# Quantised attention: roundings moved between engines, constant products added, and the experts' first products moved forward

## What was changed

The list of steps in which ScalarE rounds is now every third step and, besides, each step at which a piece occupies VectorE. From step 80 on TensorE adds one product of constants after each step (two in the drain), into a bank that nothing reads. The first three w1 products of F are issued within the drain of D (steps 131, 133 and 136), and the waits of TensorE and ScalarE for piece P are dropped or put later.

```diff
-ACT_ROUNDS = 3
+WARM_FROM = 80
+DRAIN_AT = (131, 133, 136)
...
+VECTOR_STEPS = {"Q": 1, "K": 1, "V": 1, "P": 3, "scores": 2, "probs": 2, "out": 3, "gate": 3, "rank0": 1, "rank1": 1,
+                "rank2": 1, "gate2": 3}
+ACT_ROUNDS = sorted(set(range(0, 2 * UNITS, 3)) |
+                    {i + k for i, ps in PIECES["D"].items() for p in ps for k in range(VECTOR_STEPS.get(p[2], 0))
+                     if i + k < 2 * UNITS})
+ACT_ROUNDS_TO = [sum(a <= i for a in ACT_ROUNDS) for i in range(2 * UNITS)]
...
-            by_act = j // ACT_ROUNDS + 1
-            return (rs["d_yv"], j + 1 - by_act) if j % ACT_ROUNDS else (rs["d_ya"], by_act)
+            by_act = ACT_ROUNDS_TO[j]
+            return (rs["d_ya"], by_act) if j in ACT_ROUNDS else (rs["d_yv"], j + 1 - by_act)
...
+                    def widen(i):
+
+                        (e, s), f = GROUPS[i // FT1], i % FT1
...
+                        mm(score[i % 3][:], wh, xTh[:, s, :], start=True, stop=False)
+                        mm(score[i % 3][:], wh, xTl[:, s, :], start=False, stop=False)
+                        mm(score[i % 3][:], wl, xTh[:, s, :], start=False, stop=True).then_inc(rs["f_h"], 1)
...
+                        if i in DRAIN_AT:
+                            n = DRAIN_AT.index(i)
+                            pe.wait_ge(*rounded(rs, 2 * UNITS - 1 - (2 * UNITS - 1 - n) % 3))
+                            widen(n)
                         pieces("D", i)
-
-
-                    pe.wait_ge(rs["piece_free"], NTH["D", SLOTS - 1, "P"] + 1)
...
+                        if i >= WARM_FROM:
+                            keep_warm(1 if i < 2 * UNITS else 2, 4)
+
+
                     for i in range(STEPS["F"]):
-                        if i < NF:
...
+                        if len(DRAIN_AT) <= i < NF:
+                            widen(i)
...
-                        if i < 2 * UNITS and i % ACT_ROUNDS == 0:
+                        if i in ACT_ROUNDS:
...
                     av(gelu_first[:], neghalf[:, 0:1], ACT.Gelu)
-                    act.wait_ge(rs["piece_free"], NTH["D", SLOTS - 1, "P"] + 1)
                     for i in range(STEPS["F"]):
...
+                        if i == 0:
+                            act.wait_ge(rs["piece_free"], NTH["D", SLOTS - 1, "P"] + 1)
...
-                        if i < 2 * UNITS and i % ACT_ROUNDS:
+                        if i < 2 * UNITS and i not in ACT_ROUNDS:
```

More of the change, by code:

```diff
@@ L855, in _ @@
                         pieces("C", i)
+                    NF = E1 * SLOTS * FT1
+                    def widen(i):
+                        (e, s), f = GROUPS[i // FT1], i % FT1
+                        if f == 0 and s == 0:
+                            pe.wait_ge(rs["f_wlo"], 2 * e + 1)
+                        if f == 0 and e == 0:
+                            pe.wait_ge(rs["f_xl"], s + 1)
+                        if i >= 3:
+                            pe.wait_ge(rs["f_gelu"], i - 2)
+                        wh, wl = w1h[e % WRING][:, f * P:f * P + P], w1l[e % WRING][:, f * P:f * P + P]
+                        mm(score[i % 3][:], wh, xTh[:, s, :], start=True, stop=False)
+                        mm(score[i % 3][:], wh, xTl[:, s, :], start=False, stop=False)
+                        mm(score[i % 3][:], wl, xTh[:, s, :], start=False, stop=True).then_inc(rs["f_h"], 1)
                     pe.wait_ge(rs["c_yc"], SLOTS)
@@ L892, in _ @@
                             last.then_inc(rs["d_pv"], 1)
+                        if i in DRAIN_AT:
+                            n = DRAIN_AT.index(i)
+                            pe.wait_ge(*rounded(rs, 2 * UNITS - 1 - (2 * UNITS - 1 - n) % 3))
+                            widen(n)
                         pieces("D", i)
-                    pe.wait_ge(rs["piece_free"], NTH["D", SLOTS - 1, "P"] + 1)
-                    NF = E1 * SLOTS * FT1
+                        if i >= WARM_FROM:
+                            keep_warm(1 if i < 2 * UNITS else 2, 4)
                     for i in range(STEPS["F"]):
-                        if i < NF:
[L900 to L910, removed]
+                        if len(DRAIN_AT) <= i < NF:
+                            widen(i)
                         j = i - 3
```

## The program it belongs to

```python
x = x + L0_attn(layernorm(x)); x = x + L0_xattn(layernorm(x), ctx); x = x + L0_ffn(layernorm(x))
# D: quantised attention, 16 heads of 8
quantize = lambda t: clip(round(t * 16), -128, 127) / 16
xq = quantize(layernorm(x))
q, k, v = split(xq @ quantize(Wq).T, xq @ quantize(Wkv).T)
attn = softmax(quantize((quantize(q) @ quantize(k).T) * 8 ** -0.5))
z = quantize(attn) @ quantize(v)
x = x + quantize(z) @ quantize(Wproj).T + bproj
x = x + L1_xattn(ctx, layernorm(x))                       # E
# F: 16 experts, top 4 by gate
h = gelu(layernorm(x) @ w1[e].T + b1[e])                  # hidden of 512
x = x + sum over e of gate[e] * (h @ w2[e].T + b2[e])
```

## Baseline

| | |
|---|---|
| time, median of three (us) | 1481.67 (1479.32 to 1487.56) |
| profiled execution, its own time (us) | 1477.98 |
| its span (us) | 1476.3 |
| TensorE busy | 1280.0 us, 87% |
| VectorE busy | 1001.3 us, 68% |
| ScalarE busy | 769.5 us, 52% |
| GpSimd busy | 591.0 us, 40% |
| granted TensorE clock, mean | 0.941 |

### Its profile

One profiled execution on the slowest core, in us unless ns is written; L12 is line 12 of the kernel. 1 busy time (PEld: TensorE's weight loads), 2 busy tenths in 40 slices (PEclk: granted clock), 3 DMA queues, 4 the chain that ended last, 5 costly groups with the idle time before them and its releaser, 6 DMA issues.

```text
span 1476.3 us, 22128 instructions
## 1 busy us (share of the span) xinstructions
PE 1280.0 (87%) x6749; PEld 774.7 (52%) x6839; DVE 1001.3 (68%) x2571; ACT 769.5 (52%) x1521; POOL 591.0 (40%) x1007
## 2 busy tenths in 40 slices
PE   8999999996767678999988999999977765799998
PEld 3344566543334356777733445674433433567776
DVE  6666543557886757888866765445578776588887
ACT  1654334326776555566535543443287664556564
POOL 4223201116786443444432232010187764334444
PEclk9999999999998788999989999999989986889999
DMA  7000000000000010111000000000000000101110
GB/s 255 1 1 1 1 1 0 1 1 1 1 1 2 15 43 16 52 48 46 15 29 1 1 1 0 1 1 1 0 1 2 1 1 22 36 29 44 44 44 15
DMA packets 15848, 28.74 MB, mean 19 GB/s; under 512 B 1470, under 2 KB 6130, under 8 KB 15602
## 3 DMA queue, kind: packets, MB, share of 16 engines
q1 hardware_dynamic: 15730, 27.31, 5.7%
HBM read 26.26 MB, written 1.05 MB: 18 GB/s over the span
## 4 chain that ended last, share of the span: by engine, by line
PE 63%; DVE 12%; POOL 11%; issue 10%; ACT 3%; POOLq 0%; DVEq 0%; ACTq 0%
POOL shared_acf L1628 6%; PE low_banks L920 5%; PE low_banks L793 4%; PE low_banks L922 4%; PE low_banks L921 4%; PE bank L767 3%; PE low_banks L908 3%; PE low_banks L844 2%; PE low_banks L909 2%; PE low_banks L910 2%; PE bank L853 2%; PE bank L754 2%; PE bank L611 2%; PE low_banks L840 2%; PE low_banks L780 2%
## 5 line engine op out<-in xcount | busy, mean ns | idle before, releaser
L1659 POOL TENSOR_SCALAR hidden_r<-shared_bd 128x512 fp32r<-128x512 f32 x256 | 184.9, 723 | 228.4 <-ACT shared_bd L1125 202.2
L1503 DVE TENSOR_TENSOR hidden_r<-shared_bd,hidden_r 128x512 fp32r<-128x512 f32 x256 | 188.1, 749 | 60.2 <-POOL hidden_r L1659 60.1
L1628 POOL TENSOR_SCALAR shared_acf<-shared_acf,drin 128x512 bf16<-128x512 f32 x256 | 181.8, 710 | 85.9 <-DVE drin L1478 67.3
L1111 ACT ACTIVATE shared_acf<-shared_bd 128x512 f32<-128x512 int8 x256 | 160.0, 626 | 93.0 <-POOL shared_acf L1628 87.3
L876 PE MATMUL low_banks<-cb,shared_acf 128*128 128x128 bf16 x1024 | 110.1, 237 | 96.9 <-DVE shared_bd L1470 53.0
L1125 ACT ACTIVATE shared_bd<-low_banks,small 128x512 f32<-128x512 f32 x172 | 118.1, 688 | 124.9 <-DVE hidden_r L1503 87.0
L876 PEld LDWEIGHTS low_banks<-cb,shared_acf 128*128 128x128 bf16 x1024 | 75.6, 105 | 165.6 <-POOL shared_acf L1628 88.2
L1400 DVE CUSTOM_DVE_ANT_0 low_banks<-low_banks,cb 128x128 f32<-128x128 f32 (+3 forms) x256 | 118.9, 518 | 22.8 <-PE low_banks L714 22.4
L920 PE MATMUL low_banks<-hidden_r,weights_r 128*128 128x512 f32 x256 | 110.5, 432 | 17.4 <-DVE hidden_r L1503 16.6
L1470 DVE COPY shared_bd<-low_banks 128x512 bf16<-128x512 bf16 x256 | 105.7, 416 | 29.2 <-PE low_banks L876 28.0
L921 PE MATMUL low_banks<-hidden_r,weights_r 128*128 128x512 f32 x256 | 102.6, 401 | 0.0
(11 more groups left out here) (262 smaller groups left out, 3076.4 us busy)
## 6 DMA issues: line engine op xcount, KB each, us to landing
w1F<-in_f_w SPq DMA_DIRECT2D x32, 256.0 KB, 2.6
w2F<-in_f_w SPq DMA_DIRECT2D x32, 256.0 KB, 2.6
X<-in_x SPq DMA_DIRECT2D x4, 256.0 KB, 3.0
wBk<-in_b_wk SPq DMA_DIRECT2D x1, 1024.0 KB, 10.3
out<-shared_acf SPq DMA_DIRECT2D x4, 256.0 KB, 2.7
cf<-in_const_f SPq DMA_DIRECT2D x1, 968.0 KB, 12.7
cb<-in_const_b SPq DMA_DIRECT2D x1, 864.0 KB, 14.3
small<-in_w_small SPq DMA_DIRECT2D x1, 709.0 KB
```

Of the source, the lines that this page charges most:

```text
L1111: av(Ed[:, j % 4, :], y8[:, j % 4, :], ACT.Exp, scale=1.0 / GRID, accum_out=dsum[:, j % 4:j % 4 + 1]).then_inc(rs["d_exp"], 1)
L1503: v.tensor_tensor(hl[:, j % 3, :], hid1[:, j % 2, :], hh[:, j % 3, :], ALU.subtract) \
L1628: g.tensor_scalar(Pb[:, j % 4, :], Ed[:, j % 4, :], drin[:, j % 4:j % 4 + 1], 8.0, ALU.mult, ALU.add).then_inc(rs["d_p4"], 1)
L1659: g.tensor_scalar(hh[:, i % 3, :], hid1[:, i % 2, :], 1.0, 1.0, ALU.mult, ALU.mult).then_inc(rs["f_hi"], 1)
```

## Measured

The kernel now needs 0.59% more time.

The changed kernel takes 1490.35 us (median of eight, 1479.12 to 1492.44); the kernel before, run beside it, 1479.28 us (1475.23 to 1487.56). The ratio is 1.0059 with a 95% interval of 1.0036 to 1.0081: slower by some 9 us by the ratio, 11 by the medians. In a second comparison of the two it was 1487.08 against 1475.35 us, ratio 1.0068 (1.0042 to 1.0095).

The account below looks back on a forecast made before the run. No engine was taken as full; VectorE's in-order work and TensorE's clock end the waits in the quantised attention. Terms sum to minus 3.5 to 4.5 us a round, minus 8 in all, from 1481.7 to 1474 us, range 1462 to 1486.

Parts of the forecast that it names:

- three terms: Quantised attention, per round of two sequences: rounding, constant products, experts' first products; together minus 3.5 to minus 4.5 us a round.
- in otherwise mostly idle slots; I charge a fifth: Quantised attention: added constant products, 61 x 0.215 = 13 us of TensorE a round, charged at plus 2.5 us.
- links of the chain at full clock: Drain: four 128x512 products take 0.86 us at full clock, not 1.52; some four such links give minus 2.5 us.
- The rounding term: Quantised attention: 12 of 128 roundings move to ScalarE; VectorE loses 8.2 us, half counted, minus 4 us a round.
- The experts' first products: Drain: they gain nothing, as GpSimd normalises until 1252.7 us before the first GELU; cost about 0.5 us.
- The named way to slower: VectorE's waits stay; constant products ahead of scores and transposes put half of 13 us a round on the path; 1493 us; slower 0.18.

## Looking back

### Why the prediction was right or wrong

The forecast was 1474 us, 8 us faster, from three terms; the time was 1490.35 us, above the kernel before by 11 us in the medians and 9 by the ratio. The main cause is the constant products in the drain, 26 of 128x512 in each round, in a stretch where TensorE's queue comes close to setting the end. They cost 3.1 us a drain, 14.9 us against 11.8 and 11.7 without them, and without them the loss is gone. By the ratios that is some 10 us; the drains show 6.2 of it. "Drain" is here the stretch from a round's last score to piece P's add, "loop" the stretch ahead of it from the first z8 (the rounding of the first sequence's result) to the last score.

**The step that failed: "in otherwise mostly idle slots; I charge a fifth".** The forecast priced the constant products of a round as one lot, charged 2.5 us for them, and set against that 2.5 us for links of the chain at full clock. It also counted 61 of them; with two a step in the drain there are 74, 48 in the loop and 26 in the drain, or 15.9 us at its 0.215. In the loop a fifth was about right. In the drain it was not: the 26 products are 5.6 us and cost 3.1 of them. TensorE's transposes and products by V stand there in order, with no score left to wait for, and two constant products come after each of the 13 steps: of the 10.7 us from 1235.5 to 1246.2 us in the second round's chain of waits, 5.2 us are constant products and 2.2 us the experts' products. TensorE was busy 13.0 of 14.9 us; before, 6.5 of 10.4 and 8.6 of 13.1. Part of the 5.6 us fell into gaps that TensorE had there, which is why not all of it was paid. At the end TensorE has eight constant products to run before piece P, whose operand is ready about 1 us before they end: from the last z8 to P's add it took 1.6 us before and 2.7 after.

The runs bear it out. The kernel before with the drain's parts alone took 1486.85 us (ratio 1.0041, interval 1.0022 to 1.0060). The changed kernel without the constant products in the drain took 1479.64 us, ratio 0.9988 (0.9968 to 1.0008). With every constant product cut to 128 columns, at their number and places, it took 1479.08 us (0.9985, interval 0.9966 to 1.0004), but its drains of 13.7 and 14.0 us don't show that gain; there the clock fell to 0.88.

**The clock went with about the gain that was counted, but the drain's constant products didn't buy it.** Four products by V took 0.86 in place of 1.52 us. The Trainium skill, "TensorE: Matmul & The Clock Gate", Part 1, puts 512 columns at 426.7 ns from start to start at 1.2 GHz and 215.7 ns at 2.4; the traces agree (1.71 and 0.86 us for four). Without any added product the drain took 10.3 to 10.4 us at a granted clock of 1.00, 11.6 to 12.1 at 0.85 or 0.86, and 12.3 to 13.1 at 0.72 to 0.74. So with the full clock went 1.2 to 2.8 us, where 2.5 had been forecast. But the first round had 0.94 and 10.4 us before the change, as short as at 1.00, and the changed kernel without constant products in the drain has 1.00 in both drains. So the 26 products there are all cost.

**In the loop the constant products cost under a fifth of their time, near the forecast, and the drain gave part of it back.** One a step took the loop's clock from 0.87 to between 0.90 and 0.94, two to 0.96 and 0.98. With only the moved roundings the loop took 79.9 to 80.5 us; with one constant product a step besides, 81.2 to 83.2, some 1.8 us more on average, of the 10.3 us of 48 products. Loop and drain of both rounds took 184.6 us with the roundings alone in two traces, 185.3 and 186.8 with one product a step, 185.1 with two. In the chain of waits of the roundings alone, over the second round's loop, the largest share but "issue" (time for which the profile shows no wait) is one of GpSimd's scalings, and TensorE's two largest lines have under 6% together:

```profile
by line: issue 37.6%; POOL shared_acf L1647 28.9%; POOL shared_bd L1666 7.6%; POOL xn L1590 4.5%; PE bank L914 3.2%; DVE shared_bd L1489 2.6%; POOL rstd L1575 2.6%; PE low_banks L900 2.3%; DVE shared_bd L1502 1.5%; PE bank L661 1.4%; ACT sh
```

**The rounding term had the right sign; its size is not settled.** It was minus 4 us a round, half of VectorE's 8.2 us. The moved roundings alone were faster on both chips that ran them, by about 8 us on one (ratio 0.9943, interval 0.9919 to 0.9968), which is the size forecast, and 3 on the other (0.9978, interval 0.9957 to 0.9998). The traces show less than half of the forecast, 1.8 us a round: 184.6 against 188.2 us in both.

**The experts' first products gain nothing, as forecast, and cost more than was said.** GpSimd takes the first GELU at 1253.4 us where it took it at 1252.7: it still waits for piece P, the statistics and the normalising, 6.9 us from P's add in each round (6.5 and 7.0 before). Their cost, forecast at 0.5 us a drain, was 1.3 to 1.4 us where both drains ran at clock 1.00 (11.8 and 11.7 us with them, 10.4 without).

**The named way to slower** was the constant products on the path with half of their 13 us a round, at about 1493 us (twice 6.5 us on 1481.7 would be 1494.7). They came onto it in the drain, not ahead of the loop's scores as it was put, and with 3.1 us a round; that the figure lies near the time is luck.

**What stays open.** Against the roundings with the loop's constants, the drain's parts (constant and experts' products) cost 10 to 13 us by the times; the traces show 6 to 8 us of it in loop and drain. The rest stood, in one trace, in the untouched stages ahead of the second round's D (343.3 us at a clock of 0.95, against 336.7 at 0.98), and not in another (337.2 us at 0.97). Whether the drain's products have a part in that was not settled.

### What to carry to other kernels

Filler products meant to keep TensorE's clock up cost little where TensorE waits for other engines: here under a fifth of their time in the loop. They cost far more where TensorE's queue sets or nearly sets the end, in a drain or ahead of a result that others wait for: here over half. Read the idle share of TensorE, and the clock that it has without the filler, from the stretch where the filler stands, not from the loop around it. A higher granted clock in the profile is not a gain by itself; look at whether the stretch got shorter.

### What the runs showed of the hardware

The clock of stretches that no edit touches differs between executions: over the first 160 us it was granted at 0.93, 0.94, 0.97 or 1.00, and the first score of D came at 341.1, 339.5, 336.2 or 332.7 us with it. That is as much as this change moves the time, so a single pair of spans says little here. The Trainium skill, "TensorE: Matmul & The Clock Gate", Part 1, calls the warm-up run-variable. These traces show a spread of that kind over a longer stretch, with 8.4 us between the earliest and the latest first score. The same drain, with no added product in it, took 10.3 to 10.4 us where the clock was granted at 1.00 and 12.3 to 12.4 where it was 0.72.
